# The skip sum on GpSimd, and the last mix group's square on VectorE

## What was changed

GpSimd makes the skip sum. It reads the gated copy in SBUF instead of PSUM. For that the gated copy carries the factor 0.1 itself (`S_SCALE`), and the group norm's epsilon is scaled by its square. The gated copy of group g now waits for the skip sum of group g - 2, whose `sg` buffer it overwrites, and TensorE's transposes no longer wait for it. GpSimd's small power operations (`norm_root`, `one_root`, `group_root`) are put between the skip sums in a fixed order. The square of group 6 goes from ScalarE to VectorE; VectorE squares group 4 at its turn of group 6, and group 6 at the end.

```diff
-EPS_GN = 1e-5
+S_SCALE = 0.1
+EPS_GN = 1e-5 * S_SCALE * S_SCALE
-SQ_A = (1, 3, 5, 6)
+SQ_A = (1, 3, 5)
-SQ_SLOT = {2: 0, 4: 2}
+SQ_SLOT = {2: 0, 4: 2, 6: 4}
...
 # GpSimd
-                group_root(h * PAIRS)
-                if h + 1 < HALVES:
-                    for i in range(1, PAIRS + 1):
-                        norm_root(h * PAIRS + i)
-                        one_root(i - 1, 0)
-                        one_root(i - 1, 1)
...
+                def skip(i, g):
+                    n = h * PAIRS + i
+                    if g == 0:
+                        pool.wait_ge(x_in[i % YBUF], x_uses(h, i))
+                    pool.wait_ge(sg_ready, n * GROUPS + g + 1)
+                    u = xb[i % YBUF][:, g * PIX:(g + 1) * PIX]
+                    nc.gpsimd.tensor_tensor(out=u, in0=u, in1=sg[:, (i * GROUPS + g) % 2, :], op=ALU.add).then_inc(u_done, 1)
+
+                for i in range(PAIRS + 1):
+                    front, back = i < PAIRS, i > 0
+                    ahead = back and h + 1 < HALVES
+                    for g in range(GROUPS):
+                        if front:
+                            skip(i, g)
+                        if back and g == 1:
+                            norm_root(h * PAIRS + i)
+                        if ahead and g in (3, 5):
+                            one_root(i - 1, g // 2 - 1)
+                    if ahead:
                         one_root(i - 1, 2)
+                    if front:
+                        group_root(h * PAIRS + i)
+                    if ahead:
                         for slot in range(3, GROUPS):
                             one_root(i - 1, slot)
...
 # TensorE, transposes(g); final(0) loses its wait for u_done too
                             pe.wait_ge(sg_ready, m - 1)
-                            pe.wait_ge(u_done, m - 1)
...
 # ScalarE, gated(g)
                             act.wait_ge(mix_ready, m - 1)
+                            act.wait_ge(u_done, m - 1)
...
-                                             scale=gate_of(0, i)).then_inc(sg_ready, 1)
+                                             scale=gate_of(1, i)).then_inc(sg_ready, 1)
...
 # VectorE
-                for row, factor in ((1, 0.05), (0, 0.5)):
-                    v.tensor_scalar(gate[:, row, :], gate[:, 0, :], 1.0, factor, ALU.add, ALU.mult).then_inc(gate_scaled, 1)
-                dve.wait_ge(gate_scaled, 2 * (h + 1))
+                v.tensor_scalar(gate[:, 1, :], gate[:, 0, :], 1.0, 0.5 * S_SCALE, ALU.add, ALU.mult).then_inc(gate_scaled, 1)
...
-                    def skip(g):
-
-                        j = kk * GROUPS + g
-                        if g == 0:
-                            dve.wait_ge(x_in[i % YBUF], x_uses(h, i))
-                        dve.wait_ge(sg_ready, n * GROUPS + g + 1)
-                        src = ps[:, j % 2, :].rearrange("p (q w) -> p q w", w=PITCH)[:, :, 0:W]
-                        u = xb[i % YBUF][:, g * PIX:(g + 1) * PIX].rearrange("p (q w) -> p q w", w=W)
-                        v.scalar_tensor_tensor(out=u, in0=src, scalar=gate_of(1, i), in1=u,
-                                               op0=ALU.mult, op1=ALU.add).then_inc(u_done, 1)
...
-                        if front:
-                            skip(g)
-                            if g in SQ_SLOT:
-                                mix_square(SQ_SLOT[g])
+                        if front and g in SQ_SLOT:
+                            mix_square(SQ_SLOT[g])
```

More of the change, by code:

```diff
@@ L579, in _ @@
                     nc.gpsimd.memset(xw[0].rearrange("p (y w) -> p y w", w=PITCH)[:, :, W:], 0.0).then_inc(pads_ready, 1)
-                group_root(h * PAIRS)
-                if h + 1 < HALVES:
-                    for i in range(1, PAIRS + 1):
-                        norm_root(h * PAIRS + i)
-                        one_root(i - 1, 0)
-                        one_root(i - 1, 1)
+                def skip(i, g):
[16 more added lines that the diff above has]
+                    if ahead:
                         one_root(i - 1, 2)
-                        if i < PAIRS:
-                            group_root(h * PAIRS + i)
+                    if front:
+                        group_root(h * PAIRS + i)
+                    if ahead:
                         for slot in range(3, GROUPS):
                             one_root(i - 1, slot)
[L591 to L595, removed]
         @block.tensor
@@ L786, in final @@
                                 pe.wait_ge(sg_ready, (n + 1) * GROUPS)
-                                pe.wait_ge(u_done, (n + 1) * GROUPS)
                         bank = fin_banks[f % len(fin_banks)]
@@ L802, in step @@
                     if front:
-                        pe.wait_ge(gate_scaled, 2 * (h + 1))
+                        pe.wait_ge(gate_scaled, h + 1)
                         pe.wait_ge(conv_kept, (h + 1) * C)
@@ L966, in _ @@
                                      scale=0.5 / N).then_inc(gate_ready, 1)
-                act.wait_ge(gate_scaled, 2 * (h + 1))
+                act.wait_ge(gate_scaled, h + 1)
                 mix_banks, fin_banks = MIX_BANKS[h], FIN_BANKS[h]
```

## The computation

```python
def first_block(x):
    x1 = layernorm_over_channels(x) * ln_g + ln_b
    x2 = silu(dw_conv3x3(x1))
    s = dw5x5(x2) + dw7x7_dilated(x2) + dw1x9(x2) + dw7x1(x2)
    g = sigmoid(x2.mean(axis=(2, 3)) @ w_gate.T)
    s = s * g[:, :, None, None]
    m = einsum('oc,bchw->bohw', w_mix, s)
    m = groupnorm(m, 8 groups, eps=1e-5) * gn_g + gn_b
    return x + 0.1 * (s + alpha * silu(m))

def second_block(x):          # channel attention, 8 heads, over the 3136 pixels
    q, k, v = split(std_weight(qkv_w) @ x + qkv_b)
    attn = softmax(l2_normalize(q) @ l2_normalize(k).T * temperature)
    return x + std_weight(proj_w) @ (attn @ v) + proj_b
```

## The kernel as it stood

| | before |
|---|---|
| median of 3 runs | 1341.67 us (1340.81 to 1342.32) |
| profiled execution, its own time | 1341.44 us |
| span of the profile | 1339.6 us |
| PE busy | 1192.8 us (89%) |
| DVE busy | 939.5 us (70%) |
| ACT busy | 806.5 us (60%) |
| POOL busy | 144.2 us (11%) |

### Profiler output for the unedited kernel

How to read it: one execution, slowest core, us unless ns; L and a number is a source line. 1 busy time by engine, 2 the same in 40 slices (tenths; PEclk the granted TensorE clock), 3 DMA queues, 4 the chain that set the end, 5 groups by cost and what they waited for, 6 DMA issues and landing times.

```text
span 1339.6 us, 25035 instructions
## 1 busy us (share of the span) xinstructions
PE 1192.8 (89%) x7974; PEld 740.3 (55%) x7974; DVE 939.5 (70%) x1940; ACT 806.5 (60%) x1367; POOL 144.2 (11%) x148
## 2 busy tenths in 40 slices
PE   5664999999999888898998589999999998999896
PEld 5663555555555565666665445555555555665554
DVE  5889766666766388778877666666666746767775
ACT  2334666666666666566654166666666656767762
POOL 5001000000000023333333400000000000000000
PEclk8887999999999899999999689999999998999998
DMA  9755444444443324535544364444444400233212
GB/s 164 156 118 201 125 122 122 121 116 120 122 123 85 49 71 107 141 121 142 145 97 97 111 227 123 123 122 123 120 117 119 122 14 1 97 150 140 97 49 97
DMA packets 157414, 154.71 MB, mean 115 GB/s; under 512 B 99408, under 2 KB 149200, under 8 KB 153376
## 3 DMA queue, kind: packets, MB, share of 16 engines
q1 hardware_dynamic: 156272, 153.44, 42.0%
q10 hardware_dynamic: 1072, 0.35, 0.2%
HBM read 127.55 MB, written 26.21 MB: 115 GB/s over the span
## 4 chain that ended last, share of the span: by engine, by line
PE 56%; DVE 18%; issue 18%; ACT 3%; POOL 3%; DMA 2%; DVEq 0%; SPq 0%; POOLq 0%; ACTq 0%
PE ps L653 36%; PE ps L636 5%; PE ps L639 5%; DVE xball L1334 2%; PE ps L708 2%; PE ps L734 2%; DVE zs L1136 2%; DVE zs L1240 2%; DVE xball L1388 2%; PE ps L799 2%; DMA xball<-x 2%; DVE sg L1106 2%; POOL rstd L572 2%; DVE var L1228 2%; DVE xball L1254 1%
## 5 line engine op out<-in xcount | busy, mean ns | idle before, releaser
L653 PE MATMUL ps<-xs,tabs 128*128 128x432 f16 (+3 forms) x1344 | 249.7, 341 | 0.5 <-DVE xs L1185 0.5
L653 PE MATMUL ps<-xs,mb 128*128 128x432 f16 (+3 forms) x1344 | 249.0, 341 | 0.0
L938 ACT ACTIVATE zs<-ps 127x448 f32 (+1 forms) x128 | 122.1, 954 | 192.8 <-PE ps L653 192.7
L653 PEld LDWEIGHTS ps<-xs,tabs 128*128 128x128 f16 x1344 | 131.5, 98 | 111.5 <-issue 2.1
L653 PEld LDWEIGHTS ps<-xs,mb 128*128 128x128 f16 x1344 | 131.5, 98 | 109.9
L1183 DVE CAST xs<-xs 128x448 f16<-128x448 f32 x128 | 50.4, 394 | 173.0 <-ACT xs L918 173.0
L1167 DVE TENSOR_TENSOR xs<-zs,xs 128x448 f16<-128x448 f16 (+1 forms) x128 | 120.4, 941 | 19.4 <-DVE xs L1164 12.0
L931 ACT ACTIVATE xs<-xs 63x864 f16<-63x864 f16 x128 | 116.6, 911 | 19.8 <-POOL xs L547 10.7
L799 PE MATMUL ps<-xball,ftb 128*128 128x448 f32 x224 | 109.2, 611 | 15.8 <-DVE ftb L1325 9.4
L932 ACT ACTIVATE xs<-xs 63x864 f16<-63x864 f16 x128 | 117.8, 920 | 1.5
L1186 DVE TENSOR_REDUCE xsum<-xs 128x448 f32 (+1 forms) x128 | 116.5, 910 | 0.0
(11 more groups left out here) (154 smaller groups left out, 1704.0 us busy)
## 6 DMA issues: line engine op xcount, KB each, us to landing
xball<-x SPq DMA_DIRECT2D x20, 1568.0 KB, 9.5
tabs<-tabm_dram SPq DMA_DIRECT2D x64, 448.0 KB, 3.5
mb<-tabm_dram SPq DMA_DIRECT2D x64, 448.0 KB, 3.5
y<-xball SPq DMA_DIRECT2D x15, 1568.0 KB, 5.3
xs<-x SPq DMA_DIRECT2D x8, 896.0 KB, 6.3
xs<-x SPq DMA_DIRECT2D x8, 672.0 KB, 5.3
xs<-x SPq DMA_DIRECT2D x3, 1568.0 KB, 11.2
tabs<-tab_dram SPq DMA_DIRECT2D x64, 63.0 KB
```

The costliest lines, as they stand in the source:

```text
L653: mm = nc.tensor.matmul(bank[:, cols(lo, hi)], tm[j][:, a, o:o + P], x2h[:, j % 2, b, cols(lo + d, hi + d)], start=(n_ == 0), stop=(n_ == ...
L938: nc.scalar.activation(channel(c)[0:VALID, :], ps[0:VALID, 2 + j % 2, 0:COLS], ACT.Copy).then_inc(conv_kept, 1)
```

## Expected

It took what stands last in the loop of TensorE, ScalarE and VectorE in the 16 final steps to bound the kernel. 1341.7 - 7 + 1.4 = 1336 us, 8 times in 10 between 1327 and 1349.

## On the chip

Slower: a run takes 1.8% more time than it did.

The changed kernel takes 1365.30 us (four runs, 1365.04 to 1365.82) against 1341.54 us before: the ratio is 1.0178, with a 95% interval of 1.016 to 1.0195. It is slower by 24 us, where 1336 us was forecast.

The account below looks back on a forecast made before the run.

Parts of the forecast that it names:

- 0.4 us a step: Second-half step: softmax operations after the tanh stop waiting for a VectorE skip sum, saving 0.4 us to the step's end.
- The forecast way to a loss: Gate: GpSimd sums beside busy VectorE take 1.6 us or more; 14 steps grow about 0.7 us, 1351 us; slower chance 0.30.
- the estimate of 1.0 us: GpSimd's 448-column skip sum: 1.0 us, from 2.2 ns a column; said to keep up in the second half.
- The moved square: Step's end: a square moves from ScalarE to VectorE, 0.62 us there; moving it was said to buy almost nothing.
- half a microsecond a step: Steps with attention work: 0.5 us gained in each of 14, including about 0.1 us for transposes; 7 us.
- the sum had given: Whole kernel: 1341.7 - 7 + 1.4 = 1336 us, the 1.4 us charged for first-half gates held by roots.

## Afterwards

### Why the prediction was wrong

**Main cause.** The kernel became slower because GpSimd's additions stop VectorE. A VectorE operation that begins while an addition of 1.13 us runs is not finished before the addition is, if it reads two tensors from SBUF, or copies or scales float32 from SBUF to SBUF. In the final stage of the second half four small attention operations (a multiply-add, the copy that spreads the norms to `rn`, and a scaling and a multiply-add of the softmax) grew from 352, 222, 185 and 225 ns to 745, 1032, 892 and 634 ns on average, 18.6 us in all. They are links of a chain that TensorE waits for. With one operand of each moved to PSUM and the additions left as they were, the kernel took 1334.05 us in place of 1365.30 us. The same moves in the kernel without GpSimd's sums gave 1344.38 us, against 1341.33 us without them: no gain. And 56 additions put into the kernel before, for which nothing waited, raised it from 1340.66 to 1364.86 us.

The Trainium skill states this rule in "SBUF — State Buffer", section "Who interferes with whom": a VectorE instruction with two SBUF inputs contends with a GpSimd instruction that reads SBUF, one in a two-port mode (which copies and scalar operations can enter) contends too, and whichever starts second waits for the whole of the other. This trace agrees where VectorE is second: in all seven steps the four operations ended 0.05 to 0.15 us after the addition beside them, and those with at most one SBUF input, outside the SBUF-to-SBUF copies and scalar operations, kept their lengths (348 ns for a multiply-add that reads PSUM, and, in the kernel before with the added additions, 679 ns for the skip sum on VectorE).

**The step that failed.** The prediction priced GpSimd's sum by its own length and by the buffer it holds, and let VectorE run on beside it as before: what the sum does to VectorE's other operations was put at nothing, without a reason. It measured 18.6 us in the final stage of the second half, some 2.6 us in each step that has additions. So 0.4 us a step was counted as won, because the softmax operations no longer queue behind a skip sum. They did begin earlier, at once when the tanh had ended; but the first, which had taken 0.18 us in the kernel before, took 0.99 us, as an addition was running. TensorE's product behind that chain idled 2.06 us, not 1.15 us.

**The forecast way to a loss was another.** It had GpSimd slowed by a busy VectorE to 1.6 us a sum, and the gate waiting for its buffer. The sum took 1.138 us on average against the estimate of 1.0 us, and held nothing that mattered: four buffers in place of two left the time at 1366.27 us, and ScalarE's idle time put down to a sum was 4.7 us in the whole kernel. It was VectorE that waited for GpSimd.

**From 1.8 us a step to 24 us.** At full clock a step of the second half went from 27.8 to 29.6 us. Over the seven steps that have attention work this is 12.6 us, about half the loss there. Most of the rest goes with TensorE's clock: six of the seven steps were granted 0.89 to 0.95 of full speed on average and took 31.1 to 32.6 us, where in the kernel before two were granted 0.94 and took some 29.2 us. The run with the operands in PSUM ties it to the stalls in this half: GpSimd makes the same sums there, and all seven steps take some 27.2 us at a granted clock of 1.00. Which idle time lets the clock fall was not taken apart.

**What was right.** The moved square buys nothing: alone it gave a ratio of 1.0002 (0.9993 to 1.0012). Freeing VectorE is worth some half a microsecond a step once it does free it: without the stalls the step is 27.2 us, 0.6 us below the kernel before, and the kernel takes 1334 us, near the 1336 us that the sum had given. A part of that nearness is luck: in the profiled executions some 3 us of the gain is that none of the seven steps ran below full clock, where two had done so in the kernel before, and the sum had no term for the clock.

**What stays open.** In the final stage of the first half attention operations were lengthened too (the copy to `rn` took 1.15 us in seven of its eight passes), and at full clock a step there grew from 36.7 to 37.4 us. Yet that half cost no time. Its six whole steps with attention all ran at a granted clock of 1.00 in the changed kernel and took 36.3 to 37.4 us; the kernel before ran four of the six at 0.95, and these took 37.6 to 37.8 us. So beside the same kind of stalls the clock was higher in the first half and lower in the second; why is not shown. The 1.6 us by which the changed kernel was ahead after the first half is no sure gain either: with four buffers for the gated copy in the second half alone, the second half's final stage began at 1092.82 us, against 1092.57 us in the kernel before.

### What to carry to other kernels

Before work that reads SBUF is given to GpSimd, list what VectorE does meanwhile: every operation with two SBUF inputs, or a float32 copy or scalar operation from SBUF to SBUF, can be held up until the GpSimd instruction ends, and a small one in a chain pays most (0.22 us became 1.03 us here). VectorE's busy time tells of it: it fell by 18 us where operations of 64 us had been taken off. An operand in PSUM can end it (here 1365 to 1334 us), so look at where the operands lie before the offload is given up.

### What was not expected of the hardware

GpSimd's additions were hardly lengthened by VectorE: all 112 took 1.126 to 1.185 us, though VectorE was busy 68% of the span. Here the price of sharing fell on VectorE. The other order is not tested by this trace: no addition began in one of the held operations before its last 0.2 us or so. And with VectorE's operations some 2.6 us a step longer in the second half, TensorE's granted clock was lower in six of seven steps, which took nearly as much again as the 1.8 us that a step grew at full clock; in the first half it was not lower.
